# Three feed-forward matmuls moved ahead of a block of attention scores, and two copies of ScalarE swapped

**Trace summary.** The page is one execution under the profiler, slowest core; times in us unless marked ns, Lnnn a source line. Parts: engine busy times, 40 slices in busy tenths (PEclk is TensorE's granted clock), DMA queues, the critical chain, the costliest instruction groups (busy, mean ns, idle before and its releaser), DMA issues. The chain is left out here.

```text
span 6223.5 us, 108360 instructions
## 1 busy us (share of the span) xinstructions
PE 6034.7 (97%) x32968; PEld 5134.6 (83%) x32968; DVE 3931.3 (63%) x9812; ACT 2617.3 (42%) x4904; POOL 2608.1 (42%) x1865
## 2 busy tenths in 40 slices
PE   5999999999999999999999996999999999999999
PEld 4888888888888888888888885888888888888888
DVE  4777777777777777777777774444444444444444
ACT  3444444444444444444444442333333333333332
POOL 1333333333333333333333333555555655555554
PEclk8999999999999999999999998999999999999999
DMA  2111111111111111111111113555555555555541
GB/s 69 48 44 44 47 41 47 44 44 47 42 49 41 46 45 43 48 41 48 43 44 47 42 40 102 138 143 141 143 144 143 132 140 145 137 143 144 143 105 48
DMA packets 273407, 495.61 MB, mean 80 GB/s; under 512 B 39444, under 2 KB 112148, under 8 KB 273236
## 3 DMA queue, kind: packets, MB, share of 16 engines
q1 hardware_dynamic: 202452, 363.37, 19.6%
q0 software_dynamic: 70912, 131.71, 10.4%
HBM read 370.13 MB, written 140.28 MB: 82 GB/s over the span
## 5 line engine op out<-in xcount | busy, mean ns | idle before, releaser
L1325 POOL DMA_INDIRECT out_dram<-res,goal x280 | 519.4, 1855 | 929.9 <-DVE res L1261 446.1
L619 ACT ACTIVATE e<-ps,shift 128x512 f32<-128x512 f32 x512 | 347.9, 684 | 671.1 <-DVE shift L718 635.3
L1193 ACT ACTIVATE rT_hi<-ps 128x512 fp32r<-128x512 f32 x280 | 167.9, 600 | 1040.2 <-PE ps L1129 1040.2
L1119 PE MATMUL ps<-e_hi,rT_hi 128*128 128x448 f32 x2240 | 596.9, 388 | 5.2 <-ACT rT_hi L1193 5.2
L1303 POOL TENSOR_TENSOR e_lo<-raw,e_hi 128x1792 fp32r<-128x1792 f32 x140 | 568.6, 4062 | 9.8 <-ACT e_hi L1188 6.5
L1261 DVE COPY res<-ps 128x512 f32<-128x512 f32 x280 | 193.7, 692 | 594.8 <-PE ps L1119 579.8
L1119 PE MATMUL ps<-e_lo,rT_hi 128*128 128x448 f32 x2240 | 550.8, 367 | 0.0
L1119 PE MATMUL ps<-e_hi,rT_lo 128*128 128x448 f32 x2240 | 549.4, 367 | 0.0
L904 POOL TENSOR_SCALAR ve<-ag 125x1 f32<-125x1 f32 x256 | 57.1, 223 | 1124.7 <-DVE ag L734 1087.0
L1119 PEld LDWEIGHTS ps<-e_hi,rT_lo 128*128 128x128 f32 x2240 | 421.2, 188 | 37.8
L1119 PEld LDWEIGHTS ps<-e_lo,rT_hi 128*128 128x128 f32 x2240 | 421.2, 188 | 37.3
(11 more groups left out here) (203 smaller groups left out, 15377.0 us busy)
## 6 DMA issues: line engine op xcount, KB each, us to landing
raw<-in_L_ffn_w SPq DMA_DIRECT2D x210, 896.0 KB, 5.6
X<-in_x SPq DMA_DIRECT2D x128, 750.0 KB
normed_rows<-y SPq DMA_DIRECT2D x128, 250.0 KB
out_dram<-h SPq DMA_DIRECT2D x128, 250.0 KB
rows<-normed_rows,entries POOLq DMA_INDIRECT x280, 4.8
out_dram<-res,goal POOLq DMA_INDIRECT x280
routed_entries<-entry,slot POOLq DMA_INDIRECT x256
raw<-in_L_ffn_sw SPq DMA_DIRECT2D x3, 896.0 KB
```

What stands on the lines that cost most here:

```text
L619: nc.scalar.activation(e[:, i, :], ps[:, (i + 1) % 2, :], ACT.Exp, scale=QS, bias=shift[:, i:i + 1], accum_out=total[:, i:i + 1]).then_inc ...
L1119: ins = nc.tensor.matmul(dst, lhs[a][:rows_, k, :], rhs[b][:rows_, k, 0:width], start=(k == 0 and i == 0), stop=(k == KC - 1 and i == 2))
L1325: nc.gpsimd.indirect_dma_start(out, bass.IndirectOffsetOnAxis(ap=goal[group[1] % 2][:, i:i + 1], axis=0), res[i % 2][:], None, bounds_chec ...
```

**Old kernel.**

| | before |
|---|---|
| median of 3 runs | 6224.54 us (6222.33 to 6225.37) |
| the profiled execution | 6225.23 us, its span 6223.5 us |
| mean granted TensorE clock | 0.991 |
| TensorE busy | 6034.7 us, 97% of the span |
| VectorE busy | 3931.3 us, 63% |
| ScalarE busy | 2617.3 us, 42% |
| GpSimd busy | 2608.1 us, 42% |
| from one step's first scores to the next, midway in the tower | about 28.8 us |

**Reference program.**

```python
def tok(qkv):                                    # (128, 375, 512): q, k, v of 125 channels, 512 positions
    q, k, v = jnp.split(qkv, 3, axis=1)
    w = softmax(einsum('bct,bcs->bts', q * s, k * s), axis=-1)      # s*s = 1/sqrt(125)
    return einsum('bts,bcs->bct', w, v)

h = tok(x)                                       # 128 batches of 125 tokens, 512 wide
h = h + attn(layernorm(h), Wq, Wk, Wv, Wo)       # 8 heads, 2 kv heads, rope, tanh softcap 50
h = h + ffn(layernorm(h), ...)
# ffn: out = (silu(x @ sw1) * (x @ sw3)) @ sw2   the shared network, hidden width 448
#      + for the top 2 of 8 experts: silu(xs @ w1[e]) * (xs @ w3[e]) @ w2[e], xs = x * its gate score
```

**Change tried.** On TensorE, the three matmuls `down_part(1..3, 1)` (the high part of the hidden values by the low part of w2s, batch g) stand ahead of the third block of scores and no longer behind it. On ScalarE, the high part of xT (the normed rows of batch a) stands ahead of the high part of vT (the values of batch t).

```diff
@@ TensorE
-                    if has(0):
-                        scores(2)
                     if has(3):
                         for k in range(1, HC):
                             down_part(k, 1)
+                    if has(0):
+                        scores(2)
                     if has(0):
                         scores(3)
@@ ScalarE
                         weights(2)
                         weights(3)
+                    if has(1):
+                        act.wait_ge(xT_ps.sem, xT_ps.at(a))
+                        act.wait_ge(kv_ps.sem, kv_ps.at(f))
+                        hi_part(xT, 3, P).then_inc(xT_hi.sem, 1)
+                    if has(0):
                         act.wait_ge(vT_sb.sem, vT_sb.at(t))
                         act.wait_ge(o_ps.sem, o_ps.at(a))
                         nc.scalar.activation(vT[0][:, :, :], vT_full[:, :, :], ACT.Copy).then_inc(vT_hi.sem, 1)
-                    if has(1):
-                        act.wait_ge(xT_ps.sem, xT_ps.at(a))
-                        act.wait_ge(kv_ps.sem, kv_ps.at(f))
-                        hi_part(xT, 3, P).then_inc(xT_hi.sem, 1)
```

More of the change, by code:

```diff
@@ L640, in step @@
                         weights(3)
-                        act.wait_ge(vT_sb.sem, vT_sb.at(t))
-                        act.wait_ge(o_ps.sem, o_ps.at(a))
-                        nc.scalar.activation(vT[0][:, :, :], vT_full[:, :, :], ACT.Copy).then_inc(vT_hi.sem, 1)
                     if has(1):
@@ L647, in step @@
                         hi_part(xT, 3, P).then_inc(xT_hi.sem, 1)
+                    if has(0):
+                        act.wait_ge(vT_sb.sem, vT_sb.at(t))
+                        act.wait_ge(o_ps.sem, o_ps.at(a))
+                        nc.scalar.activation(vT[0][:, :, :], vT_full[:, :, :], ACT.Copy).then_inc(vT_hi.sem, 1)
                     if has(2):
```

**Estimate beforehand.** The prediction took the chain through vT_high, vT_low, the deviation and y to bound each step, with no later wait to absorb its slip. 0.52 us over some 126 steps is 65 us: 6224.5 + 65, about 6290 us, range 6258 to 6312.

**Outcome.** Run time went up by 0.63%.

The change makes the kernel slower: 6262.67 us (6260.78 to 6263.94, 4 runs) against 6223.43 us (6221.76 to 6225.37), a ratio of 1.0063, 95% interval 1.0045 to 1.0080. The profiled execution took 6263.94 us, with a span of 6262.2 us at a mean granted TensorE clock of 0.990.

What follows compares the result with a forecast made beforehand.

Steps and rivals of the forecast that it cites:

- The direction and the chain: Attention part: swap delays vT_high, vT_low, deviation and y by some 0.6 us; TensorE waits about 1 us; slower, chance 0.91.
- The size: Whole kernel: transposes of y start 0.4 to 0.6 us later, 0.52 us a step, 65 us over some 126 steps.
- the slack ahead of the deviation: GpSimd: deviation started 0.17 us after vT_low without waiting for statistics, so vT_low's slip of some 0.6 us reaches y.
- the delay by xT_hi: ScalarE: xT_hi, 0.59 us, goes ahead of vT_high, running 2018.1 to 2018.7; vT_high ends near 2019.3, not 2018.61.
- The saving on TensorE: Ahead of the third block of scores: three matmuls fill a 0.48 us idle; transposes of xn come about 0.48 us earlier.
- The strongest way to the other side: Slack in vT_low and y chain, or vT_high not slipping: 0.48 us a step kept, about 6164 us; faster, chance 0.05.

**Why the prediction was right, and which of its terms were mis-sized.**

The change made the kernel 39 us slower (6262.67 us against 6223.43 us) because ScalarE's swap puts vT_high (the high part of the values) behind xT_hi (the high part of the normed rows). vT_high, and with it GpSimd's vT_low, start 0.47 us later in a step, and GpSimd's program has vT_low ahead of the inverse deviation from which VectorE makes y, the rows after the second norm. y is written 0.30 us later, the transposes of e (the normalised exponentials of the scores) start 0.29 us later, and the step grows by 0.29 us, 128 times. What shows it: with the matmuls moved alone, the kernel gained 22.5 us (6203.62 against 6226.12 us); with the swap alone it lost 109 us (6335.14 us); and with the whole change but vT_low moved behind GpSimd's two scatters of the routed entries it took 6146.63 us against 6226.47 us. The place of vT_low is the whole difference between losing 39 us and gaining 80 us.

Point by point:

- *The direction and the chain* were right. The forecast was that TensorE's saving ahead of the third block would end in a wait for y, because the swap delays vT_high, vT_low, the deviation and y in turn. TensorE's weight loads for y now wait 0.91 us in a step (forecast: about 1 us). That these are so near is in part luck: TensorE was ready some 0.2 us earlier than forecast, and y was written some 0.3 us earlier than forecast.

- *The size* was too large: 0.52 us a step and 6290 us were forecast, 0.29 us a step and 6262.67 us were measured, inside the range of 6258 to 6312 us but near its low end. Two terms were mis-sized.

- *First, the slack ahead of the deviation.* The prediction read the kernel before as if GpSimd started the deviation behind vT_low "without waiting for statistics", so that any delay of vT_low would reach y in full. Its own row carried an idle time of 0.17 us, put down to "issue", in front of the deviation. That was the wait for the statistics: these were written at 6.06 us after the copy of the values, vT_low ended at 6.17, and the deviation started at 6.31. Where GpSimd does go straight from vT_low to the deviation (in the change, and with the matmuls moved alone) it starts within 0.04 us of vT_low's end. The first 0.17 us of vT_low's delay therefore cost nothing. The control was the kernel before with vT_low behind the scatters: the deviation still started at 6.31 us, and the time was unchanged (6222.85 against 6226.47 us, ratio 0.9986 to 1.0006).

- *Second, the delay by xT_hi.* It was taken as xT_hi's duration, 0.59 us. The next ScalarE instruction starts 0.47 us after xT_hi's start (2037.98 and 2038.45), so 0.47 us is the price of one such instruction in ScalarE's queue. The prediction also let xT_hi start at the recorded end of the exponential ahead of it, while xT_hi started 0.11 us before that end (2037.98 against 2038.09). Together: 0.47 - 0.17 = 0.30 us, what y slipped by. The Trainium skill (Perfetto Trace Analysis, "Optimizing Scalar/DVE Operations") says that an instruction's recorded time holds a write acknowledgement which overlaps with the next instruction; this trace agrees with the overlap, 0.12 us here; what fills it no run shows.

- *The saving on TensorE* was put at 0.48 us, by the idle time in the matmul's row. It was 0.70 us: the transposes of xn (their weight loads) start at 3.08 and not 3.78 us after the copy of the values. The third block did not come earlier at all, since it still waits for the exponential; but the three matmuls ran entirely inside the wait, and the weight loads of that block, which lead the matmuls, had been idle for 0.72 us. This step erred, without effect on the outcome, since y came later than TensorE did.

- *The two parts are not independent.* Alone they would sum to +109 - 22.5 = +86.5 us, and together they cost 39 us. The earlier transposes of xn take away ScalarE's idle 0.46 us ahead of xT_hi, which the swap alone puts in front of vT_high.

- *The strongest way to the other side*, the saving kept in full (about 6164 us), was the right rival to name: it needs vT_low to have no say over y. The run with vT_low behind the scatters made that so and reached 6146.63 us. How much of that gain each of the two parts bears was not tried.

**What to carry to other kernels.**

When an instruction is moved up in an engine's queue, follow what now stands behind it through the other engines' program orders, however far ahead of its real consumer it seems: vT_low is first read by TensorE 9.7 us after y is written (in the kernel before, on average), and yet it set y's time, since GpSimd works in order. Do not pass over an idle time of 0.1 to 0.2 us ahead of an instruction: here 0.17 us, with no engine named, was a wait for the statistics. Look for the producer that ended last, as the slack of the others is part of the sum. And price a queue neighbour by the distance of two starts, not by the recorded duration.

**What the runs showed of the hardware beyond that.**

y, a VectorE tensor_scalar of 125x512 floats from SBUF to SBUF, takes 0.55 us alone and 1.45 to 1.50 us when GpSimd's vT_low (two inputs and an output in SBUF, 1.28 us) starts just ahead of it; it then ends 0.28 us after vT_low's end, while vT_low keeps its 1.28 us. With the deviation merely put ahead of vT_low, this used up 0.90 of the 0.97 us that y had come earlier (6257.56 us beside the change's 6262.67), and the same edit cost the kernel before 117 us (6342.79 against 6226.12 us). Not every VectorE instruction is slowed so: the batch statistics ahead of y lie on top of vT_low in the kernel before and take the same 0.69 us as those earlier in the step, when vT_low is not running.

The Trainium skill (SBUF — State Buffer, "Who interferes with whom") says that VectorE and GpSimd share a pair of SBUF ports as an exclusive lock: a tensor_scalar may run in a mode that takes it, whichever engine starts first keeps it for the whole instruction, and the other fully blocks. This agrees with y's 1.50 us beside 0.55 us, and with its end just behind vT_low's. That the port lock is the cause was not tried apart from moving vT_low in time.
